# Gated graph layer: first step's nodes split from the normalised x, gate weights in two transfers, masks of the additive layers in other steps

### Which function is being tuned?

```python
h = jnp.maximum(_layernorm(x), 0.0)
x = x + _L0_gnn_ref(h, adj, ...)     # gated graph layer, three steps
h = jnp.maximum(_layernorm(x), 0.0)
x = x + _L1_gnn_ref(h, adj, ...)     # additive attention, then a second one, then a transformer layer
...
def _L0_gnn_ref(x, adj, weight, w_ih, w_hh, b_ih, b_hh):
    A = (adj != 0).astype(x.dtype)
    h = x
    for i in range(3):
        m = jnp.einsum('bnd,de->bne', h, weight[i])
        aggr = jnp.einsum('bst,bsd->btd', A, m)
        h = _gru_cell(aggr, h, w_ih, w_hh, b_ih, b_hh)
    return h
```

### What does the change do?

The gate weights come in two transfers, the recurrent ones first. In the first step of a turn the nodes are no longer made by transposing `split`: ScalarE rectifies the normalised `z` directly into their high half, and GpSimd (VectorE for set 1) subtracts to get the low half. ScalarE also writes the high half of `split` there, so VectorE's cast goes. The opening, up to the second stream's first step (`step_of_second`), has a new order, and the matmuls of `stay_awake` in it go. The third folding moves to step `c = 3`, `hidden_weights` to `c = 10`. The masks of the additive layers, before in `c` = 8 to 11, stand in `c` = 1, 7, 8, 10. `hT`, free until then, is passed in as `first_nodes`.

```diff
...
-GRU_PACK = dict(gnn_weight_T=STEPS * P, wih_T=3 * P, whh_T=3 * P, b_ih=3, b_hh=3)
+GRU_PACK = dict(whh_T=3 * P, b_ih=3, b_hh=3, gnn_weight_T=STEPS * P, wih_T=3 * P)
+STATE_COLS = 3 * P + 6
...
-    fold_b = (banks["A"], banks["B"], banks["B"])
+    fold_b = (banks["A"], banks["F"], banks["D"])
...
     def load_gates(sp):
-        sp.dma_start(gru_pack[:], io["gru_pack"]).then_inc(gru_in, 16)
+        sp.dma_start(gru_pack[:, 0:STATE_COLS], io["gru_pack"][:, 0:STATE_COLS]).then_inc(gru_in, 16)
+
+    def load_folds(sp):
+        sp.dma_start(gru_pack[:, STATE_COLS:], io["gru_pack"][:, STATE_COLS:]).then_inc(folds_in, 16)
...
     def fold_gates(pe, steps):
-        pe.wait_ge(gru_in, 16)
+        pe.wait_ge(folds_in, 16)
...
+    MASKED_AT = (1, 7, 8, 10)
+
+    def first_b(m):
+        return hn_b[1] if m == 1 else r_b[m % 2]
+
+    def halved_by_pool(m):
+
+        return (0, 2, 3).index(m) + 1
+
+    def turned_before(t, k, s):
+
+        return (t * (STEPS - 1) + k - 1) * STREAMS + s
...
         nodes_in(0)
         wt.load_gates(sp)
         nodes_in(1)
+        wt.load_folds(sp)
         edges_in(0)
         edges_in(1)
         wt.load_rest(sp)
@@ -358,7 +379,7 @@
             if m >= STREAMS:
                 pe.wait_ge(r_ready, last_step(m - STREAMS))
-            turn_z(nc, pe, norm, w, GRU + m, r_b[m % 2])
+            turn_z(nc, pe, norm, w, GRU + m, first_b(m))
...
@@ -388,18 +409,26 @@
             c = number(t, k, s)
             if (t, k, s) == (0, 0, 0):
                 pe.wait_ge(wt.gates_ready, 1)
-            folding = (t, k, s) == (0, 1, 0)
-            for part, ready in ((0, hi_ready), (1, lo_ready)):
-                pe.wait_ge(ready, c + 1)
-                for g in range(G):
-                    inst = nc.tensor.transpose(turn_b[s][part][:, graph(g)], split[s][:, part, graph(g)], w["ident16"][:])
-                inst.then_inc(nodes_mm, 1)
+            folding = (t, k) == (0, 1)
+            for part in range(2):
+                if k > 0:
+                    pe.wait_ge((hi_ready, lo_ready)[part], (turned_before(t, k, s) if part == 0 else c) + 1)
+                    for g in range(G):
+                        inst = nc.tensor.transpose(turn_b[s][part][:, graph(g)], split[s][:, part, graph(g)],
+                                                   w["ident16"][:])
+                    inst.then_inc(nodes_mm, 1)
+                elif part == 0:
+                    pe.wait_ge(first_ready, t * STREAMS + s + 1)
+                else:
+                    pe.wait_ge(lo_ready, c + 1)
                 if part == 0 and not folding:
                     product(r_b[s], w["whh"], 0, split[s], ALL[:2], start=True)
             if k == STEPS - 1 and s == 1:
                 to_features((t + 1) * STREAMS)
-            if folding:
+            if folding and s == 0:
                 wt.fold_scores(pe, r_b[s])
+            elif folding:
+                wt.fold_gates(pe, range(2, STEPS))
             else:
                 product(r_b[s], w["whh"], 0, split[s], ALL[2:])
             if c > 0:
@@ -408,9 +437,12 @@
                 pe.wait_ge(A_ready, t * STREAMS + s + 1)
...
             if (t, k) == (0, 0):
-                pe.wait_ge(wt.gates_ready, (2, STEPS + 1)[s])
+                pe.wait_ge(wt.gates_ready, 2)
             for part in range(2):
-                pe.wait_ge(nodes_ready, 2 * c + part + 1)
+                if k > 0:
+                    pe.wait_ge(nodes_ready, 2 * turned_before(t, k, s) + part + 1)
+                else:
+                    pe.wait_ge((first_nodes_hi, first_nodes_lo)[part], t * STREAMS + s + 1)
                 for g in range(G):
                     inst = nc.tensor.matmul(agg_b[s][:, graph(g)], nodes[s][:, part, graph(g)],
                                             graphs_of(A, t * STREAMS + s)[:, g],
@@ -419,9 +451,9 @@
             product(z_b[s], w["whh"], 1, split[s], ALL, start=True)
             product(hn_b[s], w["whh"], 2, split[s], ALL, start=True, stop=True)
             if folding:
-                pe.wait_ge(wt.scores_ready, 1)
+                pe.wait_ge((wt.scores_ready, wt.gates_ready)[s], (1, STEPS + 1)[s])
                 product(r_b[s], w["whh"], 0, split[s], ALL, start=True)
-            if (k, s) == (0, 0):
+            if (k, s) == (0, 0) and t > 0:
...
-            if (t, k, s) == (0, 0, 0):
-                pe.wait_ge(wt.gates_ready, 3)
-                wt.fold_gates(pe, range(2, STEPS))
+
+        def step_of_second():
+
+            pe.wait_ge(A_ready, 2)
+            for part in range(2):
+                pe.wait_ge((first_nodes_hi, first_nodes_lo)[part], 2)
+                for g in range(G):
+                    inst = nc.tensor.matmul(agg_b[1][:, graph(g)], nodes[1][:, part, graph(g)], graphs_of(A, 1)[:, g],
+                                            start=part == 0 and g == 0, stop=part == 1 and g == G - 1)
+            inst.then_inc(agg_mm, 1)
+            pe.wait_ge(first_hi_ready, 2)
+            product(r_b[1], w["whh"], 0, split[1], ALL[:2], start=True)
+            candidate(0)
+            pe.wait_ge(wt.gates_ready, 3)
+            product(z_b[1], w["whh"], 1, split[1], ALL[:2], start=True)
+            pe.wait_ge(first_ready, 2)
+            product(hn_b[1], w["whh"], 2, split[1], ALL[:2], start=True)
+            pe.wait_ge(lo_ready, 2)
+            product(r_b[1], w["whh"], 0, split[1], ALL[2:])
+            product(z_b[1], w["whh"], 1, split[1], ALL[2:])
+            product(hn_b[1], w["whh"], 2, split[1], ALL[2:], stop=True)
+            pe.wait_ge(agg_hi_ready, 2)
+            product(r_b[1], w["Wc"][:, 0], 0, agg[1], ALL[:2])
+            product(z_b[1], w["Wc"][:, 0], 1, agg[1], ALL[:2])
+            pe.wait_ge(agg_lo_ready, 2)
+            product(r_b[1], w["Wc"][:, 0], 0, agg[1], ALL[2:], stop=True).then_inc(r_mm, 1)
+            product(z_b[1], w["Wc"][:, 0], 1, agg[1], ALL[2:], stop=True).then_inc(z_mm, 1)
         def run():
             wt.wake(pe)
             pe.wait_ge(wt.ident_ready, 8)
-            wt.fold_gates(pe, range(0, 1))
-            wt.stay_awake(r_b[0], 5)
             to_features(0)
-            wt.fold_gates(pe, range(1, 2))
+            wt.fold_gates(pe, range(0, 2))
+            step(0, 0, 0)
+            to_features(1)
+            step_of_second()
             for t, k, s in ORDER:
-                step(t, k, s)
+                if (t, k) != (0, 0):
+                    step(t, k, s)
                 if k == 0 and s == 0 and t > 0:
                     to_nodes(t * STREAMS - 1)
                 if k == STEPS - 1 and s == 1:
...
     def scalar(act):
-        def take_first(m):
+        def take_first_high(m):
             act.wait_ge(norm.z_turned, GRU + m + 1)
             if m >= STREAMS:
+                act.wait_ge(r_mm, last_step(m - STREAMS))
+            nc.scalar.activation(split[m % 2][:, 0, :], first_b(m)[:], ACT.Relu).then_inc(first_hi_ready, 1)
+
+        def take_first(m):
+            if m >= STREAMS:
                 act.wait_ge(zh_ready, number(m // 2 - 1, 0, m % 2) + 1)
-            nc.scalar.activation(first[m % 2][:], r_b[m % 2][:], ACT.Relu).then_inc(first_ready, 1)
+            nc.scalar.activation(first[m % 2][:], first_b(m)[:], ACT.Relu).then_inc(first_ready, 1)
+
+        def take_first_nodes_high(m):
+            act.wait_ge(norm.z_ready, G * (GRU + m + 1))
+            if m >= STREAMS:
+                act.wait_ge(agg_mm, last_step(m - STREAMS))
+            nc.scalar.activation(nodes[m % 2][:, 0, :], z_of(norm, GRU + m), ACT.Relu).then_inc(first_nodes_hi, 1)
+
+        def take_first_nodes(m):
+            take_first_nodes_high(m)
+            nc.scalar.activation(first_nodes[m % 2][:], z_of(norm, GRU + m), ACT.Relu).then_inc(first_nodes_ready, 1)
         def take_nodes(t, k, s):
             for part in range(2):
-                act.wait_ge(nodes_mm, number(t, k, s) * 2 + part + 1)
+                act.wait_ge(nodes_mm, turned_before(t, k, s) * 2 + part + 1)
                 nc.scalar.activation(nodes[s][:, part, :], turn_b[s][part], ACT.Copy).then_inc(nodes_ready, 1)
         def run(take_next):
+            take_first_nodes(0)
+            take_first_high(0)
             take_first(0)
-            take_nodes(0, 0, 0)
             for t, k, s in ORDER:
                 c, then = number(t, k, s), following(t, k, s)
                 act.wait_ge(agg_mm, c + 1)
                 nc.scalar.activation(agg[s][:, 0, :], agg_b[s][:], ACT.Copy).then_inc(agg_hi_ready, 1)
+                if (k, s) == (STEPS - 1, 0) and t < TURNS - 1:
+                    take_first_nodes((t + 1) * STREAMS)
                 if (k, s) == (0, 0):
-                    take_first(t * STREAMS + 1)
+                    if t == 0:
+                        take_first_nodes_high(1)
+                    else:
+                        take_first_nodes(t * STREAMS + 1)
+                        take_first_high(t * STREAMS + 1)
+                        take_first(t * STREAMS + 1)
```

(61 more changed lines are left out.)

### What did one profiled run look like?

One profiled execution on the slowest core, in us unless ns is written; L12 is line 12 of the kernel. 1 busy time (PEld: TensorE's weight loads), 2 busy tenths in 40 slices (PEclk: granted clock), 3 DMA queues, 4 the chain that ended last, 5 costly groups with the idle time before them and its releaser, 6 DMA issues.

```text
span 232.0 us, 5912 instructions; the slowest of 8 cores (229.7 to 232.0 us)
## 1 busy us (share of the span) xinstructions
PE 207.5 (89%) x2304; PEld 133.0 (57%) x2304; DVE 186.8 (81%) x564; ACT 145.2 (63%) x312; POOL 69.5 (30%) x69
## 2 busy tenths in 40 slices
PE   7989999999999887779899999978989999999960
PEld 3444544565444455558785666645656766876760
DVE  3699999898889697688888997866766689778883
ACT  4146566666666565888978767487645466556650
POOL 4012232322275742111123210099800120130262
PEclk9999999999999999999999999999999999999996
DMA  5980000000000000000000032120000000000112
GB/s 135 296 263 24 0 0 0 3 1 0 3 0 1 0 3 0 0 0 3 3 0 3 1 93 70 48 71 3 3 6 3 3 4 3 0 1 3 45 58 77
DMA packets 4251, 7.13 MB, mean 31 GB/s; under 512 B 640, under 2 KB 2432, under 8 KB 4096
## 3 DMA queue, kind: packets, MB, share of 16 engines
q1 hardware_dynamic: 4224, 6.76, 10.1%
HBM read 4.14 MB, written 1.05 MB: 22 GB/s over the span
## 4 chain that ended last, share of the span: by engine, by line
PE 54%; DVE 25%; ACT 7%; issue 6%; DMA 3%; POOL 3%; DVEq 1%; SPq 0%; POOLq 0%
PE bankG L1548 3%; PE bankF L1311 3%; DMA wt_gru_pack<-in_gru_pack 3%; DVE norm_stats L121 2%; DVE norm_z L156 2%; PE bankH L1548 2%; DVE gru_state L581 2%; DVE gru_kept L575 2%; PE bankH L1322 2%; PE bankD L376 2%; PE bankA L1196 2%; DVE h L156 2%; DVE gru_split L508 2%; PE bankE L376 2%; PE bankA L376 1%
## 5 line engine op out<-in xcount | busy, mean ns | idle before, releaser
L145 POOL TENSOR_TENSOR norm_rstd<-norm_vareps,minus_half 128x4 f32<-128x4 f32 x16 | 16.4, 1023 | 52.8 <-DVE norm_vareps L131 52.8
L598 POOL TENSOR_TENSOR gru_zh<-gru_z,gru_state 128x512 f32<-128x512 f32 x8 | 10.2, 1270 | 24.7 <-ACT gru_z L481 24.7
L156 DVE TENSOR_SCALAR norm_z<-x_sb,norm_mv,norm_rstd 128x128 f32<-128x128 f32 x48 | 15.0, 374 | 0.5 <-POOL norm_rstd L145 0.5
L121 DVE BATCH_NORM_STATS2 norm_stats<-x_sb 128x6 f32<-128x128 f32 x64 | 13.9, 279 | 1.6 <-DMA x_sb<-in_x 1.4
L145 POOL TENSOR_TENSOR ffn_norm_rstd<-ffn_norm_vareps,minus_half 128x4 f32<-128x4 f32 x4 | 4.1, 1024 | 30.0 <-DVE ffn_norm_vareps L131 30.0
L1468 POOL TENSOR_TENSOR ffn_rstd<-ffn_vareps,minus_half 128x4 f32<-128x4 f32 (+1 forms) x5 | 4.9, 980 | 19.1 <-DVE ffn_vareps L1673 19.0
L1548 PE MATMUL bankG<-pack,ffn_hidden 128*128 128x128 f32 x80 | 10.0, 280 | 0.5 <-ACT ffn_hidden L1581 0.5
L478 ACT ACTIVATE gru_r<-bankD,b_rz 128x512 f32<-128x512 f32 x6 | 4.1, 687 | 9.9 <-PE bankD L376 9.9
L1548 PEld LDWEIGHTS bankG<-pack,ffn_hidden 128*128 128x128 f32 x80 | 9.6, 191 | 1.2 <-DVE ffn_y L1653 0.9
L598 POOL TENSOR_TENSOR gru_zh<-gru_z,gru_first 128x512 f32<-128x512 f32 x4 | 5.1, 1266 | 17.2 <-ACT gru_z L481 17.2
L1311 PE MATMUL bankF<-attn_probs,v 128*17 128x128 f32 x256 | 10.1, 276 | 0.0
(11 more groups left out here) (387 smaller groups left out, 773.1 us busy)
## 6 DMA issues: line engine op xcount, KB each, us to landing
pack<-in_pack SPq DMA_DIRECT2D x1, 1030.5 KB, 10.4
x_sb<-in_x SPq DMA_DIRECT2D x4, 256.0 KB, 9.7
adj<-in_adj SPq DMA_DIRECT2D x4, 256.0 KB, 10.1
attn_turned<-barred SPq DMA_DIRECT2D x8, 96.0 KB, 2.1
out<-ffn_xo SPq DMA_DIRECT2D x3, 256.0 KB, 2.0
wt_gru_pack<-in_gru_pack SPq DMA_DIRECT2D x1, 579.0 KB, 6.7
attn_turned<-barred SPq DMA_DIRECT2D x8, 64.0 KB, 2.0
row_pack<-in_row_pack SPq DMA_DIRECT2D x1, 384.0 KB, 12.8
```

The lines of the kernel that those rows point to most:

```text
L121: nc.vector.bn_stats(norm.stats[i % 2][:, g, :], x[:, graph(g)])
L145: nc.gpsimd.tensor_tensor(norm.rstd[s][:], norm.vareps[s][:], w["minus_half"][:], ALU.pow).then_inc(norm.rstd_ready, 1)
L156: nc.vector.tensor_scalar(z[:, graph(g)], x[:, graph(g)], norm.mv[s][:, g, 0:1], norm.rstd[s][:, g:g + 1], ALU.subtract, ALU.mult).then_in ...
L598: nc.gpsimd.tensor_tensor(zh[s][:], z[s][:], h_of(k, s)[:], ALU.mult).then_inc(zh_ready, 1)
```

### How fast was the old version?

| what | before |
|---|---|
| time, median of 3 runs | 233.96 us (233.47 to 234.12) |
| the profiled execution | 233.75 us, span 232.0 us on the slowest core |
| spans of the 8 cores | 229.7 to 232.0 us |
| PE, DVE, ACT, POOL busy | 207.5, 186.8, 145.2, 69.5 us (89%, 81%, 63%, 30%) |
| PE and DVE share of the chain that ended last | 54%, 25% |

### What was expected?

Bound taken: two interleaved chains through ScalarE, VectorE and GpSimd, without slack at the turn, with TensorE nearly full beneath. Minus 0.7 (opening), plus 1.5 (turn), zero (masks) took 234.0 to about 234.7 us, range 232.5 to 235.9.

### Did it help?

New time over old: 1.0032, so close to no change.

The changed kernel takes 234.34 us (median of 20 runs, 233.72 at the lowest); the kernel before, run beside it, takes 233.49 us. The ratio is 1.0032, with a 95% interval of 1.0019 to 1.0045: about 0.75 us slower. The profiled execution took 235.23 us, its slowest core spans 233.5 us. Single runs of over 250 us, in which part of the cores have a lower granted clock, are left out of all ratios; one of the 20 is such a run, at 256.37 us.

The account below looks back on a forecast made before the run.

Parts of the forecast that it names:

- the turn between the two pairs of sets: Where the prediction expected a 1.5 us loss: a stop of about 1.7 us, with 0.2 us won by the dropped cast.
- The transposes that go free little: Turn between the pairs: the dropped transposes stood ahead of a candidate product that waits for VectorE, so they free little.
- TensorE stops 1.7 us for the low half, less 0.2 us for the cast: Turn: set 3's low half comes at about 56.0, TensorE wanted it at 54.06; dropped cast wins 0.2 us; 1.5 us lost.
- the four evacuations of ScalarE: Turn: four of 0.6 us between the aggregate copy at 49.19 and the sigmoid at 51.86 push the sigmoid to about 52.2.
- The opening gains 0.7 us: Opening: smaller first transfer starts VectorE about 2 us earlier, two casts go; fold wait and subtraction cost; 0.7 us gained.
- The masks are worth zero: Moved masks: perhaps 0.4 us back at the end, about as much lost to a slower cast in the second pair's first step.
- the last normalisation: End of the gated stage: takes 2.39 us beside GpSimd's product and mask; without the mask perhaps 0.4 us comes back.

### Why was the prediction right in size and direction, and where its steps missed?

The prediction said 234.7 us, slower, with a gain in the opening, a larger loss at the turn between the two pairs of sets, and nothing from the masks. The kernel takes 234.34 us against 233.49 (ratio 1.0032), so direction and size held. Both owe something to luck: faster and slower had nearly the same chance (0.38 and 0.40), and the size came out of misses that cancel. The terms (0.7 us gained, 1.5 lost, nothing from the masks) add up to 0.8 us, 0.1 more than the 0.7 between its 234.0 and 234.7 us.

**The main cause** is the turn between the two pairs of sets, where the change costs 1.41 us (0.48 between the fourth and the sixth state that VectorE writes, 0.93 between the sixth and the seventh). GpSimd makes the low half of set 3's nodes behind its product of step 6, and TensorE, which works in order, waits 1.19 us for it in the aggregation of step 7; and ScalarE has one evacuation more (an instruction that moves a result out of TensorE's bank), two in all, ahead of the aggregate copy of step 5, for which TensorE then waits 0.50 us. Moving the low half ahead of the product takes 0.66 us off the gated layer, moving the copy ahead of the evacuations 0.67, and both 1.34; with both the kernel takes 233.03 us beside 233.28 for the kernel before (ratio 0.9987), no longer measurably slower. The opening's gain of 0.8 us is real, and the turn takes it away.

**The transposes that go free little.** Right. They stood ahead of a product that waits for VectorE: without them TensorE still reached the candidate product of step 5 before VectorE's input was there, and waited 0.20 us.

**TensorE stops 1.7 us for the low half, less 0.2 us for the cast.** The mechanism was right and the size too large: the wait is 1.19 us and the stretch is 0.93 us longer. Most of the excess came from a step that failed: the four evacuations of ScalarE were to push the sigmoid of step 6 by 0.34 us, from 51.86 to 52.2, and with it the low half. They fit exactly, since the last ends as the products of TensorE are done: from the aggregate copy to this sigmoid it takes 2.67 us, before (49.19 to 51.86) and after (49.78 to 52.45).

**What was missed at the turn** is the other place with more evacuations, in front of the aggregate copy of step 5: 0.48 us. The prediction read ScalarE only in step 6. By luck this miss and the one above cancel: 1.5 us was forecast, 1.41 measured.

**What the wait was worth.** Moving the low half ahead of the product also shows that 1.19 us of wait was not 1.19 us to be had: GpSimd then reads SBUF beside VectorE's subtraction that makes the state, which takes 1.51 us in place of 0.68. The Trainium skill, page "SBUF — State Buffer", section "Who interferes with whom", says that a VectorE instruction with two SBUF inputs contends with a GpSimd instruction that reads SBUF. By that rule one of the two has to stand back, and the trace agrees: both read two SBUF tiles, GpSimd started 0.20 us before VectorE and took its usual 1.15 us, and VectorE's time grew by 0.83 us.

**The opening gains 0.7 us.** About right. VectorE begins 2 us earlier (7.15 to 5.10 us, means over the cores), and most of it turns into a wait for the first fold, 1.71 us on the mean and 2.54 us on the slowest core. In the changed kernel the first state follows the start of that fold by 11.64 to 11.75 us on every core, in the kernel before by 13.25 to 13.78. The first state comes 0.82 us earlier over seven executions. Between the third and the fourth state, where the third fold now runs, 0.19 us of it is lost again; that the fold is the cause is read from its place, not tested. With the second transfer ahead of x of set 1 the fold started 0.67 us earlier and the first state no earlier (21.06 and 20.99 us), because VectorE then waited longer for x.

**The masks are worth zero.** The sum was near, the reason wrong. The prediction let a mask in step 7 slow a cast by what the last normalisation wins. With the masks moved alone, nothing was slower in step 7 and the gated layer was 0.53 us shorter; 0.28 us of it was given back at once behind the layer, where TensorE and ScalarE had other work to end first. The kernel took 233.82 us beside 233.92 (ratio 0.9998, 0.9985 to 1.0011).

**Behind the gated layer** the prediction saw nothing, and the changed kernel is 0.57 us longer there. Two delays lead to it: those 0.28 us, which come with the masks that the prediction put at zero, and 0.34 us by which the inverse root of one layernorm starts late on GpSimd. Three memsets of an unused tile, added to the kernel before, reproduce the second at the root; how much of it alone reaches the end is open. Together with the 0.45 us that the steps from the seventh to the twelfth state gain, this leaves 0.12 us lost where the prediction had zero.

### What carries over to other kernels?

When work moves to an engine that is idle on average, look at what stands ahead of it in that engine's order and at who works in order behind it: GpSimd was 31% busy, idled 4.38 us, and then made TensorE wait 1.19 us. Count evacuations in front of each copy that TensorE waits for, in every step that gets one more, not only in the one with most. A wait that is removed is worth its length only if what ran instead of it collides with nothing: 0.66 us came back here of 1.19.

### What did the runs show that was not expected?

- The place of an instruction in GpSimd's stream can cost 0.34 us: with three instructions more ahead of it, in the changed kernel or as bare memsets, the same inverse root started 0.47 to 0.50 us after its input in place of 0.14 or 0.15. The late start goes with the fetching of instructions: an 8 KB transfer of them starts 0.62 to 0.92 us behind the late root in six kernels, and 5.5 to 5.7 us behind the punctual one in the two others. What joins the two, no run here shows.
- Between the first state and the twelfth the eight cores of one execution agree within 0.04 us, and so do kernels with the same gated layer (62.07 and 62.07 us; 63.21 and 63.21), while the first state varies from 19.98 to 22.24 us over all cores and kernels. So stretches between states told 0.2 us apart where the timed ratios, some 0.3% wide, could not.
- In the attention this agreement ends. The cores of one execution enter it within 0.05 us and leave it 0.5 to 1.3 us apart, so a difference of 0.3 us behind it cannot be read from one execution.
